# Pairwise dot products: row groups of 24 units in place of 16

## What was changed

Groups have 24 units, so that ten full groups take the place of fifteen, and `packed` has 1.5 times the size (2 x 67,584 bytes of a partition in place of 2 x 45,056). A full group is still eight stores of 16 rows, two behind each of four loads, out of twelve loads for a group and not eight. A store's row is 1.5 times as long. The sync engine's loop is unrolled, and a group's first stores stand one load earlier. The load order, the first group of 8, the last group of 4 and the four whole units stay; the group of 4 uses the other buffer.

```diff
@@ -39,14 +39,14 @@
 ROUND = FEATS + AGAIN
 
 
-UNITS_PER_GROUP = 16
+UNITS_PER_GROUP = 24
 FIRST_UNITS = 8
 LAST_UNITS = 4
 WHOLE_UNITS = 4
 PACKS = 2
 LAST_START = UNITS - WHOLE_UNITS - LAST_UNITS
 GROUP_TURN = PACKS * UNITS_PER_GROUP
-GROUP_TURNS = (UNITS - FIRST_UNITS - UNITS_PER_GROUP - LAST_UNITS - WHOLE_UNITS) // GROUP_TURN
+GROUP_TURNS = (UNITS - FIRST_UNITS - LAST_UNITS - WHOLE_UNITS) // GROUP_TURN
 TILES_PER_GROUP = UNITS_PER_GROUP * TILES_PER_UNIT
 FIRST_TILES = FIRST_UNITS * TILES_PER_UNIT
 LAST_TILES = LAST_UNITS * TILES_PER_UNIT
@@ -54,7 +54,6 @@
 ROWS = SHARED * SAMPLES_PER_TILE
 TILE_SIZE = ROWS * sum(WINDOWS)
 OUT_SIZE = TILE_SIZE * (BATCH // SAMPLES_PER_TILE - WHOLE_TILES)
-LOADS_PER_GROUP = UNITS_PER_GROUP // UNITS_PER_LOAD
 STORES_PER_LOAD = 2
 
 ORDER = [0, 4, 1, 5, 2, 6, 3, 7]
@@ -142,12 +141,11 @@
                 copy_group(eng, copy, own, turn * GROUP_TURN + FIRST_UNITS, 0)
                 eng.wait_ge(stored[1], turn * FOURS * 16 + FOURS * 16)
                 copy_group(eng, copy, own, turn * GROUP_TURN + FIRST_UNITS + UNITS_PER_GROUP, 1)
+
             eng.wait_ge(stored[0], GROUP_TURNS * FOURS * 16)
-            copy_group(eng, copy, own, LAST_START - UNITS_PER_GROUP, 0)
-            eng.wait_ge(stored[1], (GROUP_TURNS + 1) * FOURS * 16)
             for n in range(LAST_UNITS):
                 eng.wait_ge(dots_ready, LAST_START + n + 1)
-                copy_unit(copy, own, n % SLOTS, lambda rows: in_group(1, LAST_TILES, rows, n), True)
+                copy_unit(copy, own, n % SLOTS, lambda rows: in_group(0, LAST_TILES, rows, n), True)
             for n in range(WHOLE_UNITS):
                 eng.wait_ge(dots_ready, UNITS - WHOLE_UNITS + n + 1)
                 copy_unit(copy, own, n % SLOTS, lambda rows: whole[rows, n, :, :], False)
@@ -189,49 +187,39 @@
                 windows = packed[q:PARTITIONS:FOURS, buffer, (SHARED * q + 1) * tiles:(SHARED * q + 1 + WINDOWS[q]) * tiles]
                 sp.dma_start(to.rearrange("(p c) -> p c", p=ROWS), windows).then_inc(stored[buffer], 16)
 
-            def load_free(n, b, in_parts=False):
-
-                sp.wait_ge(dots_ready, (n - LOAD_RING + 1) * UNITS_PER_LOAD)
-                if in_parts:
-                    load_parts(b % LOAD_RING, n)
+
+            def store_of_group(group, q):
+                if group == 0:
+                    store(0, FIRST_TILES, 1, q)
                 else:
-                    load(b % LOAD_RING, n)
-
-
-            def loads_and_stores(n, copied_units, first, tiles, buffer, last=False):
-                for b in range(LOADS_PER_GROUP):
-                    load_free(n + b, b, last and b == LOADS_PER_GROUP - 1)
-                    if b == 0:
-                        wait_copied(sp, copied_units)
-                    for q in ORDER[b * STORES_PER_LOAD:(b + 1) * STORES_PER_LOAD]:
-                        store(first, tiles, buffer, q)
-
-            def group_turn(turn, last=False):
-                for buffer in range(PACKS):
-
-                    loads_and_stores(
-                        turn * (PACKS * LOADS_PER_GROUP) + buffer * LOADS_PER_GROUP,
-                        turn * GROUP_TURN - UNITS_PER_GROUP + FIRST_UNITS + buffer * UNITS_PER_GROUP,
-                        turn * (GROUP_TURN * TILES_PER_UNIT) - GROUP_TURN * TILES_PER_UNIT + FIRST_TILES + buffer * TILES_PER_GROUP,
-                        TILES_PER_GROUP, buffer, last and buffer == PACKS - 1)
+                    store(FIRST_TILES + (group - 1) * TILES_PER_GROUP, TILES_PER_GROUP, (group - 1) % PACKS, q)
 
             load_parts(0, 0)
-            for b in range(1, LOAD_RING):
-                load(b, b)
-            for b in range(LOAD_RING):
-                load_free(LOAD_RING + b, b)
-            loads_and_stores(LOADS_PER_GROUP, FIRST_UNITS, 0, FIRST_TILES, 1)
-            with sp.Fori(1, GROUP_TURNS) as turn:
-                group_turn(turn)
-            group_turn(GROUP_TURNS, True)
+            for n in range(1, LOADS):
+
+                read = (n - LOAD_RING + 1) * UNITS_PER_LOAD
+                if read > 0:
+                    sp.wait_ge(dots_ready, read)
+                if n == LOADS - 1:
+                    load_parts(n % LOAD_RING, n)
+                    break
+                load(n % LOAD_RING, n)
+
+                group, other = divmod(read - FIRST_UNITS, UNITS_PER_GROUP)
+                if group >= 0:
+                    if other == 0:
+                        wait_copied(sp, FIRST_UNITS + group * UNITS_PER_GROUP)
+                    behind = other // UNITS_PER_LOAD * STORES_PER_LOAD
+                    for q in ORDER[behind:behind + STORES_PER_LOAD]:
+                        store_of_group(group, q)
             wait_copied(sp, LAST_START)
             for q in ORDER:
-                store((LAST_START - UNITS_PER_GROUP) * TILES_PER_UNIT, TILES_PER_GROUP, 0, q)
+                store_of_group(PACKS * GROUP_TURNS, q)
             wait_copied(sp, LAST_START + LAST_UNITS)
             for q in ORDER:
-                store(LAST_START * TILES_PER_UNIT, LAST_TILES, 1, q)
-            sp.wait_ge(stored[1], (GROUP_TURNS + 2) * FOURS * 16)
-            sp.wait_ge(stored[0], (GROUP_TURNS + 1) * FOURS * 16)
+                store(LAST_START * TILES_PER_UNIT, LAST_TILES, 0, q)
+            for buffer in range(PACKS):
+                sp.wait_ge(stored[buffer], (GROUP_TURNS + 1) * FOURS * 16)
             for n in range(WHOLE_UNITS):
                 sp.wait_ge(whole_stored[n], 16)
 
@@ -256,7 +244,7 @@
 
     place = {pair: n for n, pair in enumerate((i, j) for i in range(FEATS) for j in range(i + 1, FEATS))}
     dots = np.empty((BATCH // SAMPLES_PER_TILE, SAMPLES_PER_TILE, PAIRS), rows.dtype)
-    groups = [FIRST_TILES] + [TILES_PER_GROUP] * (PACKS * GROUP_TURNS + 1) + [LAST_TILES]
+    groups = [FIRST_TILES] + [TILES_PER_GROUP] * (PACKS * GROUP_TURNS) + [LAST_TILES]
     by_rows = sum(groups)
     for q in range(FOURS):
         for h in range(SHARED):
```

## The computation

```python
dot = jnp.einsum('bnd,bmd->bnm', x, x)     # x: (16384, 32, 128)
iu, ju = jnp.triu_indices(32, k=1)
flat = dot[:, iu, ju]                      # (16384, 496)
```

## Where the time went without the edit

| what | value |
|---|---|
| median of 3 runs | 723.81 us (723.79 to 724.55) |
| profiled execution: its time, its span | 723.84 us, 722.0 us |
| PE busy | 533.6 us (74%) |
| VectorE busy | 482.9 us (67%) |
| ScalarE busy | 405.5 us (56%) |
| read, written | 268.44 MB, 36.14 MB |
| mean DMA rate | 422 GB/s |
| chain that ended last | DMA 78%, PE 19% |

### Profiler output for the unedited kernel

The page is one execution under the profiler, slowest core; times in us unless marked ns, Lnnn a source line. Parts: engine busy times, 40 slices in busy tenths (PEclk is TensorE's granted clock), DMA queues, the critical chain, the costliest instruction groups (busy, mean ns, idle before and its releaser), DMA issues.

```text
span 722.0 us, 36745 instructions
## 1 busy us (share of the span) xinstructions
PE 533.6 (74%) x16384; PEld 520.3 (72%) x16384; DVE 482.9 (67%) x1016; ACT 405.5 (56%) x1017; POOL 0.2 (0%) x4
## 2 busy tenths in 40 slices
PE   5876876777777776877878678686786766777765
PEld 5876876767677776877868678576786766777765
DVE  3686766668666676675767757577585766757665
ACT  3565655556555565564656646465474655645554
POOL 0000000000000000000000000000000000000000
PEclk9999999999999999998999999999999999999999
DMA  9999999999999999999999999999999999999995
GB/s 371 428 415 427 433 427 432 426 428 429 429 427 431 428 429 429 428 429 429 427 432 428 429 431 428 429 431 429 428 429 429 429 428 430 428 430 428 429 427 224
DMA packets 23660, 304.73 MB, mean 422 GB/s; under 512 B 4320, under 2 KB 4320, under 8 KB 5024
## 3 DMA queue, kind: packets, MB, share of 16 engines
q1 hardware_dynamic: 23072, 303.55, 98.9%
q10 hardware_dynamic: 576, 1.05, 0.4%
HBM read 268.44 MB, written 36.14 MB: 422 GB/s over the span
## 4 chain that ended last, share of the span: by engine, by line
DMA 78%; PE 19%; issue 1%; DVE 1%; SPq 0%; DVEq 0%
DMA x<-x_t 78%; PE gram L105 19%; DVE packed L120 0%; SPq L177 0%; DVE packed L122 0%; DVEq L67 0%; DVE whole L120 0%; SPq L184 0%; SPq L183 0%
## 5 line engine op out<-in xcount | busy, mean ns | idle before, releaser
L105 PE MATMUL gram<-x 128*64 128x64 f32 x16384 | 533.6, 229 | 181.1 <-DMA x<-x_t 153.4
L105 PEld LDWEIGHTS gram<-x 128*64 128x64 f32 x16384 | 520.3, 144 | 194.2 <-DVE packed L122 172.9
L120 DVE COPY packed<-gram 32x512 f32<-32x512 f32 x504 | 343.3, 681 | 230.7 <-PE gram L105 223.1
L120 ACT COPY packed<-gram 32x512 f32<-32x512 f32 x504 | 291.2, 578 | 306.0 <-PE gram L105 303.1
L122 DVE COPY packed<-gram 32x192 f32<-32x192 f32 x504 | 170.1, 337 | 0.0
L122 ACT COPY packed<-gram 32x192 f32<-32x192 f32 x504 | 154.3, 306 | 0.0
L120 DVE COPY whole<-gram 32x512 f32<-32x512 f32 x8 | 5.4, 681 | 2.5 <-PE gram L105 2.5
L120 ACT COPY whole<-gram 32x512 f32<-32x512 f32 x8 | 4.6, 578 | 3.5 <-PE gram L105 3.5
L120 ACT ACT_TABLE_LOAD x1 | 1.3, 1283 | 0.8 <-PEq L245 0.8
L245 POOL MEMSET const-bfloat16-1.0<- 128x1 bf16 x1 | 0.1, 102 | 0.0
L245 POOL MEMSET const-uint8-127<- 128x1 uint8 x1 | 0.1, 102 | 0.0
## 6 DMA issues: line engine op xcount, KB each, us to landing
x<-x_t SPq DMA_DIRECT2D x126, 2048.0 KB, 17.8
dots<-packed SPq DMA_DIRECT2D x60, 304.0 KB, 13.7
dots<-packed SPq DMA_DIRECT2D x60, 240.0 KB, 16.8
x<-x_t SPq DMA_DIRECT2D x4, 1024.0 KB, 11.0
whole_dots<-whole ACTq DMA_DIRECT2D x4, 256.0 KB, 7.1
dots<-packed SPq DMA_DIRECT2D x4, 152.0 KB, 15.1
dots<-packed SPq DMA_DIRECT2D x4, 120.0 KB, 16.8
dots<-packed SPq DMA_DIRECT2D x4, 76.0 KB, 2.5
```

Source lines behind the costliest of these rows:

```text
L105: last = nc.tensor.matmul(own, x[:, b, cols], x[:, b, cols], start=True, stop=True)
L120: done = copy(to[:, 0:FOURS, :, :], dots)
```

## Timing with the edit

Run time stayed within half a per cent, up by 0.31%.

The changed kernel takes 725.96 us (median of 9 runs, 725.59 to 728.32), the kernel before 723.81 us: a ratio of 1.0031, with a 95% interval of 1.0021 to 1.0040. It is slower by 2.15 us, where 1.8 us faster was forecast. The profiled execution took 725.59 us, its span is 723.8 us (before: 722.0 us).

A forecast was written before the change was run, and what follows sets the result against it. The prediction took the DMA queue to bound the kernel: 723.8 us, less 2.6 us for last loads landing sooner, plus 0.8 us taken back, gave 722.0 us, with a range of 720.6 to 724.0 us.

The forecast's parts named there:

- Only bytes count, and their total is unchanged.: In steady work, DMA at 428 to 429 GB/s with or without stores among the loads; unchanged total bytes cost nothing.
- The bytes moved behind the last loads win 2.6 us, less 0.8, because the tail has room.: At the end, 1.11 MB go behind the last loads, which land 2.6 us sooner; 0.8 us taken back for stores beside them.
- The row with a DMA share of 0.58: In the tail, DMA is 0.58 busy at 227 GB/s, so the moved bytes were claimed to fit.
- The rival that was named.: At the end, nothing of 2.6 us won, small stores held up 2.6 us: 726.4 us; slower by over 0.2%: chance 0.11.
- Forty fewer stores, priced at nothing.: In the DMA queue, forty fewer store instructions buy at most a small fraction of a microsecond each, together priced at nothing.

## Afterwards

### Why the prediction was wrong

Two things made up the miss: the bytes moved more slowly, and the tail (from the landing of the load before the last to the end) had no room for those put there. The main cause of the 2.15 us is the first. DMA slowed down from 500 us on, to 425 GB/s against 429 before, and 1.7 us were lost before the end of the loads: from 500 to 690 us a 16 KB packet of a load took 618.1 ns in mean, against 613.3 ns before. Without that, the 2.6 us that the loads were to win and the 2.7 us by which the tail grew would have cancelled; so the loads ended only 0.9 us earlier, and the span grew by 1.8 us.

The slowing goes with how the stores stand in the queue. When a group grew from 16 to 24 units, its stores still stood two behind each of only four loads: up to 816 KB of stores behind one load in place of 544 KB. With the same groups, rows and bytes, but one store behind each of eight loads (at most 456 KB behind one load), the rate was 429 GB/s again and the kernel took 721.64 us in place of 725.96 us. And with the group size alone changed in the old kernel, sync loop and all, the rate was 420 GB/s and the kernel took 727.64 us. All of these move the same bytes.

- **Only bytes count, and their total is unchanged.** This step failed. It was read from two stretches of the old kernel, one with stores issued among the loads and one in which only loads are issued, both at 428 to 429 GB/s, and carried over to larger bursts. The second stretch, 638 to 653 us, was not free of stores: in the trace, rows of the earlier stores are served until 645.5 us, 0.59 MB of its 6.44 MB, against 1.47 of 8.56 MB in the first. So the reading compared 17% of stores with 9%, in bursts of 544 KB. With 816 KB behind a load the rate from 500 to 700 us was 425 GB/s (420 with the old loop), with 456 KB it was 429 GB/s. The mean DMA share was 1.00 or 1.01 in all of them and so could not tell. The price that the sum set at nothing: the last full group, stored behind the last load, had grown by 1.11 MB, so that much less stood ahead of the load before the last. That was worth 2.6 us, and it landed only 0.9 us earlier.
- **The bytes moved behind the last loads win 2.6 us, less 0.8, because the tail has room.** This failed too, and for a reason of its own. From the landing of the load before the last to the end of the span it takes 15.2 us where the last full group has 16 units: in the kernel before, and in kernels of nine groups of 24 and of fifteen groups of 16. It takes 17.8 to 18.6 us where it has 24: in the changed kernel, in that with one store behind a load, in that with the old loop, and in one of thirteen groups of 16. So the tail pays 2.6 us or more for the 1.11 MB, not 0.8 us. With groups of 24 the term was worth nothing that shows: with a last full group of 16 the kernel took 726.51 us, with 24 725.96 us, and the intervals overlap. With groups of 16 in the unrolled stream the same step went from 725.37 to 724.06 us, 1.3 us in its favour, though in both pairs the first group's size changed as well. The row with a DMA share of 0.58 was a mean over 16 engines: one of them lagged 5 us behind the others and was busy to the end. The Trainium skill states in "DMA: Bandwidth & Descriptors", section "Queues, rings and completion order", that each DMA engine consumes its descriptors in ring order; the trace agrees for this engine, which lands its share of the last load at 711.7 us and only then, from 712.7 to 718.3 us, its shares of the eight stores issued behind it.
- **The rival that was named.** It had nothing of the 2.6 us won, because the larger last group is served ahead of or beside the last loads, and the moved bytes then hold up the tail's small stores for 2.6 us: 726.4 us. Its tail came true, with 2.7 us more, and its time is close to the 725.96 us measured. Its reason for the lost win did not: the rate was already down from 500 us on, and the last full group is issued only at 697.4 us.
- **Forty fewer stores, priced at nothing.** No run isolates this. In the trace each engine's part of a store ends in a packet of 4 bytes that takes 9 ns, so forty fewer are an estimated 0.4 us less work for every engine. Cutting every row of a group's stores in two, with twice as many stores, took 733.29 us, so many small stores are not free here; and shorter rows did not make good what the change lost.
- **The unrolled sync stream** was not priced either. With groups of 16 and the stores where they stood, it cost 1.2 us (724.96 us). With groups of 24 no loss shows: 726.47 us unrolled, 727.64 us in a loop, with intervals that overlap. It is not the change's main cost.

The 721.64 us of the spread stores lie near the forecast of 722.0 us, but not for its reason: its tail is as long as the changed kernel's, and what it wins is won before the loads end.

What stays open is how a burst of stores slows the packets. Spreading them changed two things at once, the bytes behind a load and one store in place of a pair; no run parts these. The bytes behind a load are not all of it either: with groups of 16, 544 KB at most and the unrolled stream, the rate was 425 GB/s as well, and that kernel took 725.37 us. And spreading won 4.3 us, twice what the change had lost. Groups of 16 with one store behind each load were not run; if they win as much, the larger groups have a cost of their own that spreading does not remove. Nor does a run show why one engine falls behind.

### What to carry to other kernels

When a group of output grows, try its stores spread over more loads, so that no load has more store bytes behind it than before; here that was worth 4.3 us. A mean DMA share near 1 neither shows that bytes flow at full rate nor, when it is below 1, that there is room: compare GB/s over a long stretch, and look at when the last of a transfer's sixteen parts lands. Price bytes that move behind the last loads by the engine that ends last and not by the mean: here the tail paid 2.6 us or more for 2.6 us of bytes.

### What the hardware showed that was not expected

- One DMA engine fell behind the other fifteen in the course of the run. In the kernel before, the last of a load's sixteen parts landed 1.0 us after the one before it at 349 us, and 5.0 us after it at 707 us. The profile does not name the engine. With the stores spread it was 2.4 us at 702 us, with the old loop and groups of 24 6.1 us at 708 us.
- A stretch can lose 2% of its DMA rate (420 against 429 GB/s) at a DMA share of 1.00. It is the packets that take longer: 622.5 ns in mean for 16 KB of a load from 500 to 690 us, against 613.3 ns.
- A sync stream with its loop unrolled, otherwise in the old order, cost 1.2 us of 723.8 us (1.0019, interval 1.0010 to 1.0027) in a kernel that the DMA queue bounds. The Trainium skill says in "Runtime: NRT & Kernel Launch", section "Instruction fetch mechanics", that kernels prefer full unrolling where possible; here the loop was the faster of the two with groups of 16, and with groups of 24 no difference showed.
